# Two buffer sets for the first conditioning, tanh from silu's table set, and an expert product moved

**Trace summary.** The page is one execution under the profiler, slowest core; times in us unless marked ns, Lnnn a source line. Parts: engine busy times, 40 slices in busy tenths (PEclk is TensorE's granted clock), DMA queues, the critical chain, the costliest instruction groups (busy, mean ns, idle before and its releaser), DMA issues.

```text
span 1020.5 us, 11874 instructions
## 1 busy us (share of the span) xinstructions
PE 830.0 (81%) x3920; PEld 412.5 (40%) x3920; DVE 794.5 (78%) x1251; ACT 585.7 (57%) x883; POOL 553.9 (54%) x467
## 2 busy tenths in 40 slices
PE   1222758778677999999999999999877966978998
PEld 1111324333333444444444444454333533534554
DVE  6669688979888898899888999785874797796221
ACT  5655567474758776577656676565544734735221
POOL 3334676766574666566666667572642642651421
PEclk9999978888899999999999999998999987989999
DMA  6011232222241244222432243311654012001011
GB/s 203 25 58 55 63 86 70 68 68 67 68 125 21 39 108 133 63 55 50 119 87 64 52 94 63 62 32 21 137 183 124 1 42 83 2 0 42 1 42 42
DMA packets 113453, 69.22 MB, mean 68 GB/s; under 512 B 89072, under 2 KB 93168, under 8 KB 112752
## 3 DMA queue, kind: packets, MB, share of 16 engines
q1 hardware_dynamic: 107616, 63.22, 24.0%
q10 hardware_dynamic: 5776, 5.24, 1.6%
HBM read 39.08 MB, written 8.39 MB: 47 GB/s over the span
## 4 chain that ended last, share of the span: by engine, by line
PE 45%; DVE 22%; ACT 13%; issue 10%; POOL 7%; DMA 2%; SPq 0%; DVEq 0%; ACTq 0%; POOLq 0%
PE ps_gate L1239 13%; PE ps_up L1239 12%; PE ps_o L1239 8%; PE ps_o L1383 6%; POOL qp L560 2%; POOL qp L554 2%; DVE ps_o L1041 2%; POOL split L565 2%; DVE qp L1017 2%; ACT L854 2%; DVE fwd_d L930 2%; DMA f_nat<-in_fside_BxSxS_dram 1%; ACT L718 1%; DVE src L1030 1%; DVE fwd_n L940 1%
## 5 line engine op out<-in xcount | busy, mean ns | idle before, releaser
L560 POOL TENSOR_TENSOR qp<-qp,scale 128x512 f32<-128x512 f32 x128 | 134.0, 1047 | 184.0 <-DVE qp L1023 183.6
L554 POOL TENSOR_TENSOR qp<-src,rinv 128x512 f32<-128x512 f32 x128 | 151.9, 1186 | 90.6 <-DVE rinv L1054 88.5
L1239 PE MATMUL ps_gate<-wg,yT 128*128 128x512 f16 x768 | 191.4, 402 | 5.4 <-ACT silu L718 5.1
L1239 PE MATMUL ps_up<-wu,yT 128*128 128x512 f16 x768 | 179.3, 384 | 8.3 <-DVE src L1030 8.3
L1239 PE MATMUL ps_o<-wd,hx 128*128 128x512 f16 x768 | 176.6, 380 | 5.9 <-DMA hx<-split 5.9
L710 ACT ACTIVATE ps_o<-qp 128x512 f32<-128x512 f32 x128 | 76.8, 600 | 106.5 <-DVE qp L1023 106.0
L1239 PEld LDWEIGHTS ps_gate<-wg,yT 128*128 128x128 f16 x768 | 78.7, 104 | 101.4 <-issue 19.8
L1239 PEld LDWEIGHTS ps_up<-wu,yT 128*128 128x128 f16 x768 | 75.3, 99 | 100.0 <-DVE src L1030 12.3
L1239 PEld LDWEIGHTS ps_o<-wd,hx 128*128 128x128 f16 x768 | 75.0, 98 | 94.0 <-DMA hx<-split 7.4
L565 POOL TENSOR_TENSOR split<-qp,split 128x512 f16<-128x512 f32 x80 | 102.2, 1277 | 12.4 <-ACT split L703 12.3
L582 POOL TENSOR_TENSOR wd<-qp,wd 128x512 f16<-128x512 f32 x32 | 44.5, 1389 | 116.8 <-ACT wd L773 116.8
(11 more groups left out here) (199 smaller groups left out, 1402.6 us busy)
## 6 DMA issues: line engine op xcount, KB each, us to landing
f_nat<-in_fside_BxSxS_dram SPq DMA_DIRECT2D x6, 1024.0 KB, 6.3
src<-in_L_ffn_gate_w_dram SPq DMA_DIRECT2D x16, 256.0 KB, 2.7
x_nat<-in_x_dram SPq DMA_DIRECT2D x4, 1024.0 KB, 7.9
x_res<-in_x_dram SPq DMA_DIRECT2D x16, 256.0 KB, 2.6
src<-in_L_ffn_up_w_dram SPq DMA_DIRECT2D x16, 256.0 KB, 2.6
src<-in_L_ffn_down_w_dram SPq DMA_DIRECT2D x16, 256.0 KB, 3.1
x_dram<-x_res SPq DMA_DIRECT2D x16, 256.0 KB, 2.7
x_nat<-x_dram SPq DMA_DIRECT2D x3, 1024.0 KB, 5.0
```

Of the source, the lines that this page charges most:

```text
L554: nc.gpsimd.tensor_tensor(blocks(qp[:, u % 4, :]), blocks(src[:, u % 4, :]), spread(rinv[:, u % 4, :]), ALU.mult).then_inc(s_qp, 1)
L560: nc.gpsimd.tensor_tensor(at, at, spread(scale[:, u % 4, :]), ALU.mult).then_inc(s_deq, 1)
L1239: ins = t.matmul(bank_, lhs(a, k), rhs(c, k), start=first and k == 0 and n == 0, stop=last and k == nk - 1 and n == 2)
```

**Starting point.**

| | before |
|---|---|
| median of 3 runs | 1024.63 us (1024.31 to 1025.69) |
| the profiled execution's own time | 1022.19 us |
| its span in the trace | 1020.5 us |
| TensorE matmul busy | 830.0 us (81%) |
| VectorE busy | 794.5 us (78%) |
| ScalarE busy | 585.7 us (57%) |
| GpSimd busy | 553.9 us (54%) |
| table loads of ScalarE | 119 of 1.283 us |

**Computes.**

```python
def _bi_wkv(r, k, v, w, u, time_emb):
    tf = jax.nn.sigmoid(jnp.sum(time_emb, axis=-1))[:, None, None]
    decay = jnp.exp(-jnp.exp(w))[None, :] * (0.5 + 0.5 * tf[:, :, 0])
    ek = jnp.exp(jnp.minimum(k, 30.0))
    ekv = ek * v
    # nf, df: scans a = a * decay + ekv_t, b = b * decay + ek_t; nb, db: the same in reverse
    euk = jnp.exp(jnp.minimum(u + k, 30.0))
    num = nf + nb - ekv + euk * v
    den = df + db - ek + euk
    return jax.nn.sigmoid(r) * (num / jnp.maximum(den, 1e-08)) * (0.8 + 0.2 * tf)

# x is (4, 512, 512); f, the side input, is k and v of both layers
h = jax.nn.silu(mx_linear(y, gate_w)) * mx_linear(y, up_w)      # 2048 wide, blocks of 32 in FP8 values
x = x + mx_linear(h, down_w)
...
for e in range(8):                                              # rank 128, two experts a row
    out = out + combine[:, e, None] * (y @ Wa[e] @ Wb[e])
x = x + out
```

**Modification.** The first batch's chunks use the same two sets of buffers as the last two batches' (in the last quarter of the weight buffers, whose own weights come later), the copy of f then waits for the chunk before the last alone, and the exponentials wait for the quotient of the chunk before the last. The first batch's chunks begin at steps 0, 1, 3, 5 instead of 0, 2, 4, 6, and its lags from `a1` on are one more. `a3` stands ahead of `a1` and `a2` in VectorE's step. A load of silu's table set stands ahead of each tanh of the first layer's conditioning. The starts of the late chunks are written out, with the same steps as before. In an expert step that turns an f, the second product of the expert before goes ahead of the wait for that f's copy, and of the spread. The sum of squares on GpSimd goes one expert step sooner.

```diff
@@ -67,9 +67,9 @@
 
 def conditioner_steps(begins):
 
-    starts = [(0, 2, 4, 6), [begins[0] + 0 + 11 * c for c in range(4)]]
+    starts = [(0, 1, 3, 5), [begins[0] + 0 + 11 * c for c in range(4)]]
     starts += [[begins[1] - 9 + 16 * n + 4 * c for c in range(4)] for n in range(4)]
-    after = [(0, 1, 1, 2, 1, 1, 2, 2, 3), (0, 1, 1, 2, 3, 5, 6, 12, 13)] + [(0, 1, 1, 2, 2, 3, 4, 4, 5)] * 4
+    after = [(0, 1, 1, 2, 2, 2, 3, 3, 4), (0, 1, 1, 2, 3, 5, 6, 12, 13)] + [(0, 1, 1, 2, 2, 3, 4, 4, 5)] * 4
     plan = {stage: {} for stage in STAGES}
     for j, chunks in enumerate(starts):
         for c, step in enumerate(chunks):
@@ -85,7 +85,8 @@
 def late_conditioner_steps():
 
     lags = {"f": 0, "a1": 1, "a2": 1, "a3": 2, "ln": 2, "b": 3}
-    return {stage: {8 * n + 2 * c + lag: (6 + n, c) for n in range(2) for c in range(4)}
+    begins = (0, 2, 4, 6, 8, 10, 12, 14)
+    return {stage: {begin + lag: (6 + k // 4, k % 4) for k, begin in enumerate(begins)}
             for stage, lag in lags.items()}
 
 
@@ -249,7 +250,7 @@
 
         def chunk_buffers(j, c):
 
-            if j // KC < NB + 2:
+            if KC <= j < KC * (NB + 2):
                 return ek[c % 2], fT[:, :], eu, ekv[:, :]
             return late_e[:, c % 2, 0, :], late_f[:, c % 2, 0, :], late_e[:, c % 2, 1, :], late_f[:, c % 2, 1, :]
 
@@ -386,7 +387,7 @@
         s_out = sem("s_out")
         s_outd = sem("s_outd")
 
-        AT_X, AT_SQUARES, AT_LOGITS, AT_SUM, AT_NORMS, AT_LOW, AT_ROUTER = 0, 3, 4, 4, 5, 4, 5
+        AT_X, AT_SQUARES, AT_LOGITS, AT_SUM, AT_NORMS, AT_LOW, AT_ROUTER = 0, 3, 4, 3, 5, 4, 5
         NCD, NCE, NPU, NLN = 6, 4, 2, 2
         NRT = 15
 
@@ -648,9 +649,11 @@
 
             def cond_x(j, c):
                 act.wait_ge(s_ftr, j + 1)
-                if not (isinstance(j, int) and j == 0):
+                if j > KC:
                     act.wait_ge(s_cd, j * NCD)
-                nc.scalar.activation(fT[:, :], turn(("f", j // KC, c))[:, :], ACT.Copy).then_inc(s_fT, 1)
+                elif j >= 2:
+                    act.wait_ge(s_cd, (j - 1) * NCD)
+                nc.scalar.activation(chunk_buffers(j, c)[1], turn(("f", j // KC, c))[:, :], ACT.Copy).then_inc(s_fT, 1)
 
             def cond_tanh(j, c):
                 act.wait_ge(s_xtr, j + 1)
@@ -659,6 +662,8 @@
             def cond_e(layer, j, c):
                 e, f_, eu_, _ = chunk_buffers(j, c)
                 act.wait_ge(s_fT, j + 1)
+                if 2 <= j < KC:
+                    act.wait_ge(s_ce, (j - 1) * NCE)
                 nc.scalar.activation(e, f_, ACT.Exp).then_inc(s_ek, 1)
                 nc.scalar.activation(eu_, f_, ACT.Exp, bias=uv[:, layer, c:c + 1]).then_inc(s_eu, 1)
 
@@ -842,6 +847,7 @@
                     j, c = COND["ft"][u]
                     cond_x(j * KC + c, c)
                 if u in COND["th"]:
+                    nc.scalar.preload_act_table_set("silu_and_others")
                     j, c = COND["th"][u]
                     cond_tanh(j * KC + c, c)
                 if u in GATES:
@@ -1202,15 +1208,15 @@
                     j, c = COND["b"][u]
                     (base_b if j >= NB else cond_b)(j * KC + c, c, j % NB,
                                                     lambda: j > 1 and dve.wait_ge(s_ytr, 4 * (j - 1)))
+                if u in COND["a3"]:
+                    j, c = COND["a3"][u]
+                    cond_a3(j // NB, j * KC + c, c, j % NB)
                 if u in COND["a1"]:
                     j, c = COND["a1"][u]
                     cond_a1(j // NB, j * KC + c, c, j % NB)
                 if u in COND["a2"]:
                     j, c = COND["a2"][u]
                     cond_a2(j // NB, j * KC + c, c, j % NB)
-                if u in COND["a3"]:
-                    j, c = COND["a3"][u]
-                    cond_a3(j // NB, j * KC + c, c, j % NB)
                 if u in ROWS:
                     rows_y(0, ROWS[u])
                 if u == 0:
@@ -1409,12 +1415,15 @@
                     if after % NE == 0:
                         pe.wait_ge(s_ylo, (b + 2) * KC)
                     first(after // NE, after % NE)
-                if g in LATE["f"]:
+                late = g in LATE["f"]
+                if late and g:
+                    second((g - 1) // NE, (g - 1) % NE)
+                if late:
                     j, c = LATE["f"][g]
                     pe.wait_ge(s_fT, j * KC + c + 1)
                 if after < NB * NE and after % NE:
                     spread(b, e + 1)
-                if g:
+                if g and not late:
                     second((g - 1) // NE, (g - 1) % NE)
                 if following and e == AT_NORMS:
                     norms(b + 1)
```

**Outcome.** The kernel now needs 1.6% less time.

The changed kernel takes 1008.41 us (median of 4 runs, 1007.75 to 1009.38) against 1024.48 us before (1024.31 to 1025.69): a ratio of 0.9841, 95% interval 0.9824 to 0.9858, so 16.1 us or 1.6% less: a gain clear of the noise, and under 2%. The profiled execution took 1008.49 us, its span is 1006.8 us. ScalarE's table loads fell from 119 to 105; the busy time of the other engines hardly moved.

The account below looks back on a forecast made before the run. Chains of waits, not one full engine, were taken to bound the start and expert stage; TensorE or VectorE bound the work between. 1024.6 - 14 + 1.5 - 8 - 1 = 1003 us, range 994 to 1014.

Parts of the forecast that it names:

- The start: First 95 us: own buffers let the next chunk's exponentials come earlier, ending VectorE's idle time; 14 us gained over three rounds.
- later first scans: At the start: the first chunk's scans begin a step later, costing 1 or 2 us, entered as 1.5 us.
- 4.8 us in each of three rounds: In the first 95 us: exponentials end near 70.3 instead of 75.2 us, saving about 4.8 us a round, 14 us.
- The second product ahead of the wait: Expert stage: done before TensorE's wait for f's copy, it fills idle time; 12.7 us on the chain, 8 counted as gain.
- the four places counted: Expert stage: places where the chain goes through the second product, 2.59, 3.77, 2.59 and 3.79 us, 12.7 in all.
- the rival of the forecast: Expert stage: second product waits on GpSimd, delaying the spread 2.6 us at eight late steps, 21 us; 1034 us; slower 0.04.
- Fewer table loads for tanh and silu: From 94 to 730 us, ScalarE 62 to 64% busy: at most 1 or 2 us gained, entered as 1 us.

**Why the prediction was right in its total and wrong in two terms.**

The forecast was 1003 us (994 to 1014), the time is 1008.41 us. The sum was 1024.6 - 14 + 1.5 - 8 - 1: the start, its later first scans, the second product of each expert moved ahead of a wait, and fewer table loads.

**The start: 14 us less 1.5 for the later first scans.** Right in its mechanism and its net, with both sizes somewhat off. This is the main cause of the measured outcome: with the start's change alone (two buffer sets, the chunks' earlier steps, the third scan stage first) the kernel took 1011.31 us against 1023.09 us before on the same chip, 11.8 of the 16.1 us, and in the traces the first y tile comes 12.55 us earlier (83.75 instead of 96.30 us). The mechanism was the one named: VectorE stood idle 5.24 us in a round for the next chunk's exponentials, and with buffers of its own the chunk's exponentials stand behind the logarithm of the one before. They were forecast to end near 70.3 instead of 75.2 us, just as VectorE ran dry, and VectorE's minimum now starts 0.13 us after VectorE ran out of work. "4.8 us in each of three rounds" wasn't the shape: the rounds went from 21.3, 21.6 and 21.6 us to 13.6, 21.1 and 17.3, 12.4 us in all and not 14. In the last one 0.9 us went into the minimum itself, which took 1.55 us instead of 0.69 beside a product of GpSimd. The 1.5 us of later first scans didn't come: the first scan began at 16.00 us, and at 16.11 before. So 12.5 us net was met by two small misses that cancel. Behind that start 2.3 us were lost that had no term, 1.8 of them in the DMA that turns the first y tile (4.89 instead of 3.13 us).

**The second product ahead of the wait: 8 us to be gained.** This step failed, in sign too. With the product put back behind the spread of the routing weights the kernel took 1004.93 us, so the move costs about 3.5 us by the medians; with the sum of squares put back as well it took 1005.13 us (1000.27 to 1009.17). Of the four places counted, one paid: VectorE's finishing sums of the first batch lost their wait of 6.18 us, and the lead, which is how much earlier the changed kernel starts the same instruction, grew by 5.8 us there. At the other three it stayed level within 0.4 us. The chain listed the second product behind ScalarE's copy and the spread, but what sets the next expert product goes through the spread, ScalarE's copy of it, a table load, the exponentials and VectorE's minimum. From the expert product of step 2 to that of step 3 it was 6.35 us before and is 6.35 us now. The time that TensorE gained, it then spent waiting 2.08 us for ScalarE, ahead of the logits.

And at the router's logits, 32 small matmuls in steps 4 and 12, the move did harm: the lead fell by 5.0 us between the expert products of steps 3 and 5, and by 5.2 between those of steps 11 and 13. There the copy of f had ended 3.6 us before TensorE came to need it (788.2 and 791.8 us), so there was no wait to fill, and the second product's 2.59 us only put the spread off. That was the rival of the forecast (delay of the spread by 2.6 us), which came true at the steps of the logits, though not because of GpSimd and not at all eight. The other part is the clock. Before, the logits' matmuls took 3.71 us at a granted clock of 1.00, behind an idle time of 0.88 us; now they come after idle times of 2.08 and 1.11 us, with 0.66 us of transposes between them, and take 6.97 us at 0.50. Windows of the kernel before, then of the changed one (stretch and length in us, busy time of PE, PEld, DVE, ACT and POOL, then PEclk, the mean granted clock):

```profile
799.17:802.88 3.71, 3.71 (x33) 3.66 (x34) 3.64 (x6) 3.71 (x5) 0.00 (x0) 1.00 0.02 4
```

```profile
780.75:787.72 6.97, 6.97 (x33) 6.92 (x34) 6.90 (x7) 4.55 (x7) 4.79 (x2) 0.50 0.01 2
```

In the four kernels with the second product ahead, the logits of steps 4 and 12 took 6.3 to 7.0 us; in the four with it behind the spread, 3.5 to 5.8. So the move brings the longer logits. That the idle times ahead of them are what lowers the clock isn't shown: with the second product put back the first of them had no idle time in front and still a mean clock of 0.78.

**Fewer table loads for tanh and silu: 1 us.** Right in sign, mis-sized. Without silu's set, from which tanh comes too, the kernel took 1017.14 us, so the set gives 8.7 us. Of these 3.4 us are loads: with twelve needless loads put behind the tanh again, the kernel took 1011.82 us, and its lead is 3.6 us smaller from the gated product 27 on. A smaller figure for the set comes from the two kernels that have the new start and neither change of the expert stage, on two chips: 1011.31 us without it and 1005.13 with it, 6.2 us. ScalarE was 62 to 64% busy from 94 to 730 us, which the forecast took for room, but a load stands just ahead of the gated product's silu, which frees TensorE's bank and feeds VectorE's product; a mean over 636 us says nothing of that. Twelve loads of 1283 ns are 15.4 us, though, so most of their time was hidden all the same. The load is 1283 ns every time, and the next activation starts 1.30 us after the load did. "ScalarE: Activation LUTs" of the Trainium skill, section "What ACT_TABLE_LOAD costs", gives the same 1283 ns, and a drain of about 1380 ns on top for a switch of the set; the trace has the first and no sign of the second.

Of the other 5.3 us, 3.35 are granted clock at one place. Between the gated products 57 and 60 of the first layer's 64 the number of loads is the same, five, but these are the windows of the kernel before and of the changed one:

```profile
684.00:689.00 5.00, 5.00 (x38) 4.45 (x37) 3.91 (x6) 0.63 (x1) 4.92 (x5) 0.87 0.00 0
689.00:694.00 5.00, 5.00 (x13) 1.79 (x12) 2.52 (x3) 0.09 (x1) 1.81 (x2) 0.50 0.27 52
```

```profile
669.00:674.00 5.00, 5.00 (x41) 4.26 (x39) 3.94 (x7) 0.63 (x1) 4.92 (x5) 1.00 0.01 2
674.00:679.00 5.00, 5.00 (x25) 2.25 (x23) 2.50 (x3) 3.11 (x4) 1.71 (x2) 1.00 0.27 52
```

TensorE is busy throughout in both, and does 13 matmuls in five microseconds at 0.50 (1.2 GHz) against 25 at 1.00 (2.4 GHz). In the kernel before the dip comes behind the first batch's logits, 32 matmuls of nine columns, which the changed kernel has in the same place without a dip. It is in the traces of all three kernels without silu's set and in none of the five with it. Each of these is one execution, and why the set should decide it isn't shown: it may be the moment at which the stage begins. The last 2 us or so (2.8 by the two traces) arise between 187 and 355 us; from the gated product 12 to 15, for one, the kernel without the set had a mean granted clock of 0.89 and took 31.8 us, where the one with the needless loads had 1.00 and took 31.4. Why the clock differs there stays open too.

**The sum of squares a step sooner** had no term. With it put back the kernel took 1008.15 us, no difference. With the second product put back too the medians again show none (1004.93 and 1005.13 us), while the traces do: in the expert stage 3.8 us lost with the sum moved, 1.8 gained with it in place, one execution each. So its price stays open.

Put together: the second product came out 11.5 us worse than its term, silu's set 7.7 us better, and the start alone gave 11.8 us instead of 12.5. That leaves 4.5 of the 5.4 us by which the total is off, and 0.9 us within the spread of the runs. Two errors of opposite sign kept the total inside its range; that was luck.

**What to carry to other kernels.**

An idle time that comes back in every round because a buffer is still in use was the term that held here: give the next round its own buffer, and read from the rows how far the other engine can then run ahead. A piece of work on the chain is worth moving only if what follows depends on it; follow the way from one round's result to the next (here 6.35 us before and after) rather than add up pieces. Work moved ahead to fill a wait is a delay at every step that has no such wait.

**What the runs showed of the hardware.**

The granted clock of TensorE fell to 0.50 with TensorE fully busy, behind 32 matmuls of nine columns (windows above), and cost 3.35 us in one place, while in the changed kernel the same work ran without such a fall. Such a group of 32 took between 3.5 us at a granted clock of 1.00 and 7.0 us at 0.50 in the eight traces. A load of the table set that is already there costs 1283 ns like any other. A product of 128x1 on VectorE took 2.13 us beside a sum of 128x1024 on GpSimd, and 0.16 us without it; it ended when the sum did, at 785.3 us. The DMA that turns the first y tile took 3.13 us in the kernel before and 4.80 to 4.89 us in the seven kernels that begin it some 12 us sooner.
